# Experts' down product computed transposed, 512 wide, from rounded parts and rests

## The diff under test

The down product is now computed transposed: the weights of the chunk are TensorE's stationary side, and the hidden chunk, 512 tokens wide, its moving side, so that the sum in PSUM is y transposed. Weights and hidden chunk each come as a rounded part and a rest, and three products of them are added, the one of the two rests left out: six matmuls per chunk. The parts of the weights are made on the chip during batch 0, as those of the other weights are (38 units instead of 25 for gate, up and down), and are loaded into the tile `first_w`, which also holds the first weights of the self-attention; that load now comes after the last down product. The rounded part of the hidden chunk is made by ScalarE (`round_hidden`), its rest by VectorE (`rest_hidden`). At the end of a batch ScalarE copies the sum out of PSUM (`save_yT`) and TensorE turns it back with eight transposes (`turn_back`). The last chunk of the last batch keeps the float32 product (`last_down`). In the order of TensorE, down products stand later than before: two chunks behind in the last batch, and behind some of the scores beside the attention.

The diff, cut to its core:

```diff
-UNITS = GU_FROM + CH
+DOWN_FROM = GU_FROM + CH
+UNITS = DOWN_FROM + -(-CH // 2)
+SPLIT_HEADS = H - 1
...
-        self.wd = tile(f"wd_{self.lag}_{b}", [P, BUFS, D])
+        self.wd = m.first_w[:, :, :, :, :].rearrange("p k s c n -> p k s (c n)")
+        self.chunks = CH if self.lag == 1 else CH - 1
+        self.wd_last = tile(f"wd_last_{b}", [P, D]) if self.lag == 2 else None
         self.cwB = tile(f"cwB_{self.lag}_{b}", [P, BUFS, S])
         self.act_g = tile(f"act_g_{self.lag}_{b}", [P, 2, S])
-        self.hidden = tile(f"hidden_{self.lag}_{b}", [P, 2, S])
+        self.yT = self.act_g if self.lag == 1 else tile(f"yT_{b}", [P, DC, S])
+        self.hidden_hi, self.hidden_lo = (tile(f"{n}_{self.lag}_{b}", [P, 2, S], F32R) for n in ("hidden_hi", "hidden_lo"))
...
-        sp.dma_start(self.wd[:, n % BUFS, :], self.io["wd"][n]).then_inc(self.m.wd_in[n % BUFS], 16)
+        at = n % 2 * D
+        sp.dma_start(self.wd[:, n % 2, :, :].bitcast(F32), self.m.halves[DOWN_FROM + n // 2].rearrange("p (s n) -> p s n", s=2)[:, :, at:at + D]) \
+          .then_inc(self.m.wd_in[n % 2], 16)
 
     def sync(self, sp, router):
         m, b = self.m, self.b
         router.load_gate(sp)
-        load_first(sp, m, b + 1)
+        sp.wait_ge(m.qk_done, (b + 1) * (2 * H))
         for n in range(BUFS):
             self.load_gu(sp, n)
-            self.load_d(sp, n)
+            if n < 2:
+                self.load_d(sp, n)
+        if self.lag == 2:
+            sp.dma_start(self.wd_last[:, :], self.io["wd"][CH - 1]).then_inc(m.wd_last_in, 16)
...
-            if BUFS <= k + 1 < CH:
-                self.load_d(sp, k + 1)
...
+            n = k + 2 - self.lag
+            if 2 <= n < self.chunks:
+                sp.wait_ge(m.down_done, b * CH + (n - 1))
+                self.load_d(sp, n)
         load_early(sp, m, b + 1)
+        if b + 1 < B:
+            sp.wait_ge(m.down_done, b * CH + CH)
+        load_first(sp, m, b + 1)
...
     def down(self, pe, n):
+
         m, b = self.m, self.b
-        pe.wait_ge(m.wd_in[n % BUFS], b * (16 * LOADS[n % BUFS]) + 16 * (n // BUFS + 1))
+        pe.wait_ge(m.wd_in[n % 2], b * (16 * DOWN_LOADS[n % 2]) + 16 * (n // 2 + 1))
+        pe.wait_ge(m.hidden_hi_ready, b * CH + (n + 1))
+        terms = [(c, w, self.hidden_hi) for c in range(DC) for w in range(2)] + [(c, 0, self.hidden_lo) for c in range(DC)]
+        for i, (c, w, hidden) in enumerate(terms):
+            if i == 2 * DC:
+                pe.wait_ge(m.hidden_lo_ready, b * CH + (n + 1))
+            last = pe.matmul(self.ps[4 + c][:, :], self.wd[:, n % 2, w, c * P:(c + 1) * P], hidden[:, n % 2, :],
+                             start=(n == 0 and i % 2 == 0 and i < 2 * DC), stop=(n == self.chunks - 1 and i >= 2 * DC))
+        last.then_inc(m.down_done, 1)
+
+    def last_down(self, pe):
+
+        m, b, n = self.m, self.b, CH - 1
+        pe.wait_ge(m.wd_last_in, 16)
         pe.wait_ge(m.hidden_ready, b * CH + (n + 3))
         for t in range(TB):
-
-            last = pe.matmul(self.ps[4 + t // 2][:, (t % 2) * D:(t % 2 + 1) * D], self.hidden[:, n % 2, t * P:(t + 1) * P],
-                             self.wd[:, n % BUFS, :], start=(n == 0 and t % 2 == 0), stop=(n == CH - 1 and t % 2 == 1))
-        if n == CH - 1:
-            last.then_inc(m.down_done, 1)
+            last = pe.matmul(self.ps[t // 2][:, (t % 2) * D:(t % 2 + 1) * D], self.act_g[:, n % 2, t * P:(t + 1) * P],
+                             self.wd_last[:, :], start=(t % 2 == 0), stop=(t % 2 == 1))
+        last.then_inc(m.last_down_done, 1)
+
+    def turn_back(self, pe, ident, bank):
+
+        m, b = self.m, self.b
+        for c in range(DC):
+            pe.wait_ge(m.yT_saved, b * DC + (c + 1))
+            if c == 0 and self.lag == 1:
+                pe.wait_ge(m.yT_saved, b * DC + DC)
+            for t in range(TB):
+                last = pe.transpose(self.ps[bank + t // 2][:, (t % 2) * D + c * P:(t % 2) * D + (c + 1) * P],
+                                    self.yT[:, c, t * P:(t + 1) * P], ident[:, :])
+        last.then_inc(m.y_done, 1)
+
+    def save_yT(self, act):
+        m, b = self.m, self.b
+        act.wait_ge(m.down_done, b * CH + self.chunks)
+        for c in range(DC):
+            act.activation(self.yT[:, c, :], self.ps[4 + c][:, :], ACT.Copy).then_inc(m.yT_saved, 1)
+
+    def round_hidden(self, act, n):
+        m, b = self.m, self.b
+        act.wait_ge(m.hidden_ready, b * CH + (n + 3))
+        if self.lag == 2 and n >= 2:
+            act.wait_ge(m.down_done, b * CH + (n - 1))
+        act.activation(self.hidden_hi[:, n % 2, :], self.act_g[:, n % 2, :], ACT.Copy).then_inc(m.hidden_hi_ready, 1)
+
+    def rest_hidden(self, engine, n):
+
+        m, b = self.m, self.b
+        engine.wait_ge(m.hidden_hi_ready, b * CH + (n + 1))
+        engine.tensor_tensor(self.hidden_lo[:, n % 2, :], self.act_g[:, n % 2, :], self.hidden_hi[:, n % 2, :].bitcast(F32), ALU.subtract) \
+              .then_inc(m.hidden_lo_ready, 1)
 
     def silu(self, act, n):
         m, b = self.m, self.b
         act.wait_ge(m.gu_done, b * CH + (n + 1))
+        if self.lag == 2 and n >= 2:
+            act.wait_ge(m.hidden_lo_ready, b * CH + (n - 1))
...
-        dve.tensor_tensor(self.hidden[:, n % 2, :], self.act_g[:, n % 2, :], self.ps[self.banks[n % 2][1]][:, :], ALU.mult) \
+        dve.tensor_tensor(self.act_g[:, n % 2, :], self.act_g[:, n % 2, :], self.ps[self.banks[n % 2][1]][:, :], ALU.mult) \
            .then_inc(m.hidden_ready, 1)
 
     def result(self, dve):
         m, b = self.m, self.b
-        dve.wait_ge(m.down_done, b + 1)
         dve.wait_ge(m.y_whole, b * TB + TB)
+        if self.lag == 2:
+            dve.wait_ge(m.last_down_done, 1)
+            for t in range(TB):
+                dve.tensor_tensor(m.y[:, t, :], m.y[:, t, :], self.ps[t // 2][:, (t % 2) * D:(t % 2 + 1) * D], ALU.add).then_inc(m.y_begun, 1)
+        dve.wait_ge(m.y_done, b + 1)
+        bank = 4 if self.lag == 1 else 2
...
+            if self.lag == 2:
+                dve.wait_ge(m.y_begun, t + 1)
+            dve.tensor_tensor(m.y[:, t, :], m.y[:, t, :], self.ps[bank + t // 2][:, (t % 2) * D:(t % 2 + 1) * D], ALU.add) \
                .then_inc(m.result_ready, 1)
...
-                if n:
-                    x.down(pe, n - 1)
+                if n > 1:
+                    x.down(pe, n - 2)
                 if n == 1:
                     router.transpose(pe, consts[0])
-            x.down(pe, CH - 1)
+            x.down(pe, CH - 2)
+            x.last_down(pe)
+            x.turn_back(pe, consts[0], 2)
...
+                if n > 0:
+                    x.round_hidden(act, n - 1)
+            x.save_yT(act)
...
+                if n > 0:
+                    x.rest_hidden(dve, n - 1)
                 x.hide(dve, n)
...
+                        scores(other[0], coming, 1)
                         down(at)
-                        scores(other[0], coming, 1)
                         fold_g((2, 3))
                         up(at + 2)
                         scores(other[1], coming, 0)
@@ -1066,16 +1144,16 @@
                         scores(other[0], coming, 1)
                         if coming == 1 and pair == PAIRS[1]:
                             fold_o((2, 3))
+                        up(at + 2)
                         down(at + 1)
-                        up(at + 2)
                         scores(other[1], coming, 0)
                         if coming == 1 and pair == PAIRS[1]:
                             fold_o((4, 5))
                         up(at + 3)
-                        down(at + 2)
                         scores(other[1], coming, 1)
                         if coming == 1 and pair == PAIRS[1]:
                             fold_o((6, 7))
+                        down(at + 2)
                     else:
                         up(at)
                         down(at - 1)
@@ -1086,8 +1164,8 @@
                         transpose_r(other[0], last_s)
                         project(other[0], FRONT)
                         up(at + 3)
+                        project(other[0], BACK)
                         down(at + 2)
-                        project(other[0], BACK)
...
-            project(t3, BACK)
+            project(t3, BACK[:2])
+            if beside:
+                experts.turn_back(pe, ident, 4)
+            project(t3, BACK[2:])
...
                         sweep(pair, 1, s, 1)
+                        rounded(at)
                         save_scores(other[0], coming, 0)
                         sweep(pair, 2, s, 0)
                         chunk(at + 1)
                         save_scores(other[0], coming, 1)
                         sweep(pair, 2, s, 1)
+                        rounded(at + 1)
                         chunk(at + 2)
                         sweep(pair, 3, s, 0)
                         save_scores(other[1], coming, 0)
                         sweep(pair, 3, s, 1)
+                        rounded(at + 2)
```

(49 more changed lines are left out.)

## What the kernel has to compute

```python
x = hidden                    # 4 x 512 x 256, float32
x = x + attn(layernorm(x))    # Q, K, V from hidden and memory; 3 times: scores, entmax15, weights @ V; @ Wo.T
x = x + ffn(layernorm(x))     # below

h = rmsnorm(x, ln1_w)         # causal self-attention, 16 heads of 128
x = x + attention(h) @ wo
t = rmsnorm(x, ln2_w).reshape(-1, 256)
probs = softmax(t @ gate_w.T)
cw = top-6 of probs, divided by their sum, zero elsewhere        # T x 16
g = einsum('td,eid->eti', t, eg_w)
u = einsum('td,eid->eti', t, eu_w)
hh = silu(g) * u
routed = einsum('eti,edi,te->td', hh, ed_w, cw)
shared = silu(t @ sg_w.T) * (t @ su_w.T) @ sd_w.T
out = x + routed + shared
```

## The kernel as it stood

| what | value |
|---|---|
| median of 3 runs | 2007.68 us (2005.57 to 2008.66) |
| the profiled execution | 2010.93 us, its span 2009.0 us |
| mean granted TensorE clock | 0.97 of full speed |
| TensorE matmul busy | 1808.5 us (90%) |
| VectorE busy | 1353.7 us (67%) |
| ScalarE busy | 1024.1 us (51%) |
| GpSimd busy | 615.9 us (31%) |
| HBM traffic | 96 GB/s over the span |

### Its profile

One profiled execution on the slowest core, in us unless ns is written; L12 is line 12 of the kernel. 1 busy time (PEld: TensorE's weight loads), 2 busy tenths in 40 slices (PEclk: granted clock), 3 DMA queues, 4 the chain that ended last, 5 costly groups with the idle time before them and its releaser, 6 DMA issues. The chain is left out here.

```text
span 2009.0 us, 26494 instructions
## 1 busy us (share of the span) xinstructions
PE 1808.5 (90%) x8514; PEld 1479.4 (74%) x8514; DVE 1353.7 (67%) x4187; ACT 1024.1 (51%) x2449; POOL 615.9 (31%) x1048
## 2 busy tenths in 40 slices
PE   7764589999899999999999999999999989999898
PEld 6553477778777777778777777777777777777787
DVE  5999975444999985443899985543899986453311
ACT  2666645552666654552577653553467753554111
POOL 0445515540344331220234431221243441222022
PEclk9898699999999999999999999999999999999899
DMA  4222217731223313220222233220232221420264
GB/s 134 79 79 94 79 63 258 254 133 51 83 92 99 104 61 115 74 74 27 88 93 92 92 98 103 76 74 11 67 121 92 92 84 54 145 75 22 94 211 150
DMA packets 87096, 195.26 MB, mean 97 GB/s; under 512 B 10352, under 2 KB 37744, under 8 KB 86960
## 3 DMA queue, kind: packets, MB, share of 16 engines
q1 hardware_dynamic: 84272, 191.47, 28.4%
q10 hardware_dynamic: 2688, 2.11, 0.3%
HBM read 165.62 MB, written 27.92 MB: 96 GB/s over the span
## 5 line engine op out<-in xcount | busy, mean ns | idle before, releaser
L586 PE MATMUL bank<-tT_hi,w_parts 128*128 128x512 f32 x800 | 290.8, 424 | 19.1 <-ACT act_g L604 10.2
L1286 DVE BATCH_NORM_STATS2 bn_True<-r_True 128x6 f32<-128x512 f32 x432 | 268.7, 691 | 2.3 <-ACT r_True L1134 2.3
L896 POOL TENSOR_SCALAR r_True<-R_True,tau_True 128x256 f32<-128x256 f32 x432 | 196.7, 475 | 170.9 <-DVE tau_True L1312 170.9
L1134 ACT ACTIVATE r_True<-R_True,neg_tau_True 128x256 f32<-128x256 f32 x432 | 179.4, 498 | 85.1 <-DVE tau_True L1312 85.1
L569 POOL TENSOR_TENSOR act_g<-act_g,cwB 128x512 f32<-128x512 f32 x88 | 111.9, 1271 | 353.0 <-ACT act_g L604 353.0
L1580 POOL TENSOR_SCALAR prob_of<-prob_of,rinv_of 128x128 f32<-128x128 f32 x192 | 100.4, 542 | 333.2 <-DVE rinv_of L1774 333.2
L951 PE MATMUL bank<-fold_G,wT_True 128*128 128x256 f32 x768 | 175.7, 382 | 26.5 <-ACT R_True L1124 18.1
L586 PEld LDWEIGHTS bank<-tT_hi,w_parts 128*128 128x128 f32 x800 | 154.5, 193 | 57.0 <-issue 12.1
L596 PE MATMUL bank<-wd,hidden 128*128 128x256 f32 x800 | 190.3, 382 | 1.2 <-DVE hidden L612 1.2
L1124 ACT ACTIVATE R_True<-bank,one_less_max_True 128x256 f32<-128x256 f32 x288 | 111.8, 471 | 155.8 <-DVE one_less_max_True L1266 155.8
L951 PEld LDWEIGHTS bank<-fold_G,wT_True 128*128 128x128 f32 x768 | 143.0, 190 | 52.0 <-issue 25.6
(11 more groups left out here) (264 smaller groups left out, 3826.2 us busy)
## 6 DMA issues: line engine op xcount, KB each, us to landing
w_parts<-halves SPq DMA_DIRECT2D x132, 512.0 KB, 3.4
first_w<-halves SPq DMA_DIRECT2D x32, 512.0 KB, 3.2
w_parts<-halves SPq DMA_DIRECT2D x16, 1024.0 KB, 5.8
halves<-parts_beside_first SPq DMA_DIRECT2D x25, 512.0 KB, 2.9
wd<-in_wd SPq DMA_DIRECT2D x100, 128.0 KB, 3.5
halves<-parts_False SPq DMA_DIRECT2D x24, 512.0 KB, 2.9
cwB<-cw_dram SPq DMA_DIRECT2D x32, 256.0 KB, 4.0
tT<-in_units SPq DMA_DIRECT2D x25, 256.0 KB, 3.6
```

Of the source, the lines that this page charges most:

```text
L586: last = pe.matmul(self.ps[bank[which]][:, :], self.wgu[:, n % BUFS, w, which, c, :], t[:, c, :], start=(i == 0), stop=(i == len(terms) - 1))
L896: last = pool.tensor_scalar(r[:, i, j, e, :], R[:, pair[i], j, e, :], BIG, tau[:, i, 2 * j + e:2 * j + e + 1], ALU.min, ALU.max)
L1134: last = act.activation(r[:, i, j, e, :], R[:, pair[i], j, e, :], ACT.Relu, bias=neg_tau[:, pair[i], 2 * j + e:2 * j + e + 1])
L1286: dve.bn_stats(bn[:, k % 2, i, j, :], r[:, i, j, :, :].rearrange("p e n -> p n e")).then_inc(m.stats_done, 1)
```

## A guess before measuring

The prediction took VectorE to set the pace beside the memory attention and TensorE in the last batch's experts alone. It summed 2007.7 + 33 - 7 = 2034 us, slower, between 2010 and 2052.

## Timing with the edit

Change in run time: +6.2%.

The changed kernel takes 2132.62 us (median of 4 runs, 2126.37 to 2142.31), against 2008.17 us of the kernel before on the same chip. The ratio is 1.0625, with a 95% interval of 1.0606 to 1.0645: slower by about 124 us. The profiled execution has a span of 2139.5 us and a mean granted TensorE clock of 0.94, against 2009.0 us and 0.97. It is the longest of the four, so the two spans differ by 130.5 us.

The account below looks back on a forecast made before the run.

Parts of the forecast that it names:

- The experts alone in the last batch: Last batch, TensorE never pausing: 0.32 us less per chunk over 24 chunks, about 7 us gained after the turning back.
- VectorE is the fuller engine beside the memory attention: In one of three stretches of some 245 us, VectorE is busy 228.75 us, TensorE 224.07, so VectorE sets the pace.
- TensorE's saved time is of no use there: Beside the memory attention, TensorE's 8 us saved per stretch gain nothing while VectorE sets the pace.
- VectorE's 25 more operations: Beside the memory attention: 15 to 17 us of new work per stretch against some 8 us idle, taken as 11 us more.
- the sum of the stretch: Each of three stretches beside the memory attention was to grow by 11 us, 33 us in all.
- VectorE's 229 us: VectorE's busy time, 228.75 us, in one stretch of some 245 us beside the memory attention before the change.
- The thirteen more units to split: First batch: splitting thirteen more weight units was taken as hidden, adding no time.
- The strongest way to the other side: Beside the attention, new operations vanish in VectorE's slack, TensorE sets the pace: about 1980 us; faster by over 0.2%: chance 0.13.
- the 24 us of matmul time: Three stretches beside the memory attention: TensorE's shorter down products, 8 us each, counted as gain only in the rival case.

## Afterwards

### Why the prediction was wrong

The prediction said 2034 us (2010 to 2052), slower; the kernel before took 2008 us and the changed one 2133 us. The direction was right, the size was missed by 99 us.

- **The experts alone in the last batch would give 7 us.** They gave 5.1. The period of a chunk fell from 4.46 us to 4.08 us, by 0.38 instead of the 0.32 us forecast: the eighteen matmuls take 0.227 us each, which the forecast had rounded to 0.23. One wait of 2.4 us for gate and up weights, and the turning back of the result behind the last product (1.04 us for eight transposes, about 1 forecast), took part of it away.
- **VectorE is the fuller engine beside the memory attention, and TensorE's saved time is of no use there.** The first half rests on a window that misses the end of the stretch. A stretch is 265 us long, not 245, and over all of it TensorE is busy for 241.0 us and VectorE for 237.2: neither is clearly the fuller one. The second half was borne out, but not tried by itself: with the rests not made and no wait for them, TensorE was busy for 236 us and the stretches still took 266 us, with the roundings on ScalarE and the turning back in them. The misreading does not explain the miss, as the price of the work itself, below, came out near.
- **VectorE's 25 more operations would cost 11 us a stretch.** As a price of the work this was near: with the rests made, but TensorE not waiting for them, the stretches took 271.5 to 273.9 us, 8 us more than before on average, and with the rests left out as well they were 5.7 to 8.1 us shorter.
- **The step that failed** is the sum of the stretch, 11 us for each and 33 us in all, which counted what the new operation occupies and left out what waits for it. The three stretches grew by 43.1, 40.2 and 40.0 us, 123 in all. The prediction treated the new work as busy time on the fuller engine, added it to VectorE's 229 us, and took the other engines as followers. But each rest is also a point at which TensorE stops. In VectorE's list the rest stands behind blocks of sums and search steps: it is begun on average 6.6 us after the hidden chunk is there, and 3.5 us after ScalarE has rounded it. TensorE, in order, stood before the third product for up to 4.0 us, 32.8 us in one stretch. The transposes and scores behind it in TensorE's list came later by as much, and VectorE waited 29.0 us for them (3.2 in the same stretch before). A delay that starts on VectorE thus comes back to VectorE. With that wait removed alone, the third product reading the rounded part in place of the rest, the kernel took 2042.8 us instead of 2132.6, each stretch 273 us instead of 306 on average, and VectorE waited 3.9 us for scores. With all work and all waits kept, but 12 of the 25 down products of a stretch moved behind the transposes and scores in TensorE's list, it took 2051.7 us; TensorE then waited 3.6 us for the rests and VectorE 0.8 us for scores. This is the main cause: 81 to 90 of the 124 us.
- **TensorE's clock** had no term in the sum. Behind a pause of 3.5 us the granted clock was 0.52, the lower of its two levels (1.2 GHz), and sixteen transposes took 3.45 us instead of the 2.2 of the kernel before. Over a stretch it fell from 0.99 to 0.93. With the pauses filled by 88 superfluous matmuls per stretch the clock was 0.99 and the kernel 28 us faster, at 2104.5 us. That part is inside the 81 to 90 us, as the clock was back at 0.98 to 0.99 in both of those kernels. Also, the same attention of batch 1 took 307.9 us at a clock of 0.92 in the profiled execution of the changed kernel and 298.6 us at 0.97 in that of the kernel with only 25 units split, whose lists are the same there. The Trainium skill, in "TensorE: Matmul & The Clock Gate", section "Why this matters for your kernels", advises against long idle gaps between bursts of matmuls, as the clock falls back to half; the 0.52 behind the 3.5 us pause here agrees. The same trace also shows the clock at 0.50 in each half microsecond from 1130.5 to 1133.5 us (1.00 up to 1130.0 and again from 1134.0), behind two shorter waits of 0.98 and 1.53 us with four matmuls between them.
- **The thirteen more units to split were taken as hidden.** They were not: the self-attention of batch 0 grew by 13.1 us, and with only 25 units split the growth was gone (that stretch took 201.3 us against 203.0 before, the kernel 2118.3 us). GpSimd makes the parts and also scales the attention weights for TensorE, in one list; it stood up to 7.4 us before a unit in transit, and TensorE's waits for the scaling rose from 1.2 to 9.6 us. That is most of the growth; TensorE was also busy 4.4 us longer there, at a granted clock of 0.98 instead of 1.00. The DMA engines were busy for 0.61 of that self-attention, 0.50 before, and a unit took 4.3 us from the issue of its load to its landing, 3.6 before (medians); whether that traffic alone would lengthen it was not tried.
- **The strongest way to the other side**, the new operations vanishing in VectorE's idle time, did not happen: even with no wait for them the kernel stayed at 2042.8 us.

The accounts close: of the 130.5 us between the two profiled spans, 99 us in the three stretches vanish with the wait on the rests, 21 us more with the rests themselves, 13 us lie in the self-attention of batch 0, and 5 us were gained at the end; the remaining 3 us beside the attention were not looked for. The profiled execution of the changed kernel was the longest of its four, 10 us above their median, so these parts are some per cent larger than those of the medians.

### What to carry to other kernels

When an operation is added on one engine whose result another engine waits for, price it twice: its busy time, and the distance in each list from where its input is ready to where it stands, and from where it stands to where it is waited for. If the waiting engine's list holds, behind the wait, work that the first engine needs next, the two delays add up in a ring, and an engine can be less busy in spite of more work, here VectorE with 82% instead of 90% of a stretch. Move the consumer behind the other engine's next inputs before blaming the work: here the order alone was worth 81 us, over three times the 24 us of matmul time that the prediction counted for those stretches.

### What the hardware showed that was not expected

Adding matmuls made the kernel faster: 88 more per stretch, in pauses of 1.5 to 3.5 us, took the granted clock from 0.93 to 0.99 and 10.5 to 13.1 us off a stretch of some 306 us. A 512-wide matmul of the rounded type starts every 0.23 us at full clock, whether it is one of the gate and up products or of the down product, and a chunk's down product of six took 1.36 us (from 2086.89 to 2088.25 below, where the next gate product begins); the float32 form, with the same 2.72 us for gate and up, took 4.46 - 2.72 = 1.74 us.

```profile
2086.89 1.07 PE L617 MATMUL bank<-hidden_hi,first_w 128*128 128x512 f32 x4
2087.80 0.62 PE L617 MATMUL bank<-hidden_lo,first_w 128*128 128x512 f32 x2
2088.25 0.39 PE L604 MATMUL bank<-tT_hi,w_parts 128*128 128x512 f32 x1
...
2090.97 1.07 PE L617 MATMUL bank<-hidden_hi,first_w 128*128 128x512 f32 x4
```

The saving was real where the experts stand alone, and beside the attention no stretch became shorter by it.
